# Cross attention's last batch in three parts, x of the next stage loaded early, stacks loaded one stage ahead, and self attention's sums one step ahead

## The chip, the cores and the metric

The kernel runs on one core of one Trainium2 chip. The metric is the device time of one launch in microseconds (us). Beside it stands the profile of one execution, taken by the hardware profiler. TensorE (PE; PEld is its weight load), VectorE (DVE), ScalarE (ACT), GpSimd (POOL) and SyncE (SP) are the engines; 16 DMA engines serve the queues of SP, ACT and POOL.

## The reference, cut to what matters

Six residual blocks, each behind a layer normalization, work on x of shape (8, 256, 512) in float32, that is 2048 rows of 512.

```
x = x + L0_attn(layernorm(x))                     # gated linear recurrence
x = x + L0_xattn(layernorm(x), ctx, mask, mask)   # cross attention, 16 heads of 16
x = x + L0_ffn(layernorm(x))                      # mixture, 8 experts, top 2, F = 256
x = x + L1_attn(layernorm(x))                     # causal self attention, 16 heads of 32
x = x + L1_xattn(layernorm(x), ctx, ctx)          # attention over channels
x = x + L1_ffn(layernorm(x))                      # mixture, 16 experts, top 2, and a shared one

def L0_xattn(target, source, target_mask, source_mask, ...):   # target (8, 256, 512): channels, t
    q, k, v = (W @ target or source + b).reshape(8, 16, 16, 512)
    mask = target_mask[:, :, :, None] * source_mask[:, :, None, :]
    dot = mask * (q.T @ k / sqrt(16)) - (1 - mask) * 1e6
    return (softmax(dot, axis=-1) * mask) @ v                  # (8, 16 * 16, 512)

def L0_ffn(x):
    p, idx = top_k(softmax(x @ router_w), 2)
    p = p / p.sum(-1)
    return sum over the two chosen experts e of p_e * (silu(x @ gate_e) * (x @ up_e)) @ down_e

def L1_attn(h):        # the axes of x are read as (sequence 8, batch 256, hidden 512)
    q, k, v = split((h @ w_qkv.T + b_qkv).reshape(8, 256, 16, 96), 3)
    return softmax(causal(q @ k.T / sqrt(32))) @ v, joined over heads, @ w_dense.T + b_dense
```

## The kernel before

The program is a row of stages, each a `Stage` with its own SBUF buffers and semaphores and a block in which every engine has its own instruction stream; a stage ends when all its engines are through. In order: `rg_lru`, `cross_project` (names xproj), `cross_attend` (xatt), `moe` for the first mixture (moe0), `self_attend` (sattn), `channel_attend` (cattn), `moe` for the second (moe1). Between the stages the rows travel through DRAM (x1 into the cross attention, x2 out of it), except that x stays in SBUF from moe0 into self attention and from channel attention into moe1.

**cross_project** loops over 8 batches. TensorE projects q, k and v of one batch (about 12 us a batch). ACT splits q and k into three bfloat16 parts each and stores them in `q_parts` and `k_parts` on its own queue. POOL multiplies v with its mask and, at the end of each batch, waits for its own multiplications and stores v in `v_aug` (L658, 1 MB a batch). Early in the stage POOL also stores the masks (`q_mask`, `k_mask`, nine DMAs). SP loads x and ctx of batch n + 2 when batch n is through. POOL's wait for all v stores and ACT's for all stores of parts end the stage.

**cross_attend** runs over 8 batches of 4 groups of 4 heads, 32 groups in all. A group works from one slot of three stacks: q and k (384 KB each, the bfloat16 parts one above the other, with mask rows, 48 KB of DMAs) and v (256 KB). `load` issues the nine DMAs of a slot on SP; of the 8 slots 6 are filled ahead (`LOADED`), each after POOL has set the constant rows of k. TensorE computes each score twice: once for the row maxima (L894, read by DVE at L968), three groups ahead (`AHEAD`), and once for the exponentials (L911, read by ACT), and multiplies with v (L903). So the stage begins with 48 maxima of three groups before the first exponential. ACT reads the result of a group out into `total`. For the softmax's denominators, a batch goes through DRAM: SP moves the sums of all four groups out of `total` into `den` (`spread_sums`, L814), DVE inverts them, SP stores them and loads them back broadcast over rows (`spread_inverses`, L825), the ratio is multiplied and added to x (POOL's `divide` and `add_residual`; DVE for the last batch, L995), and SP stores the result (`store_x`, L807). All of this happens one batch late, between the groups of the next; the last batch's comes after its last group, with nothing of this stage beside it.

**moe0.** SP loads the first two tiles of x, the identity, the other 14 tiles (4 MB in all), then the router's weights and constants, the weights of experts 0 to 2, and, by `prefetch`, 4.2 MB of weights of self attention; then the pad rows of `y_rows` and the results y. DVE normalizes lots of four tiles (`statistics` at L2079, `normalize`), TensorE transposes them (L1872) and scores them (L1883, L1891), ACT stores the normalized rows (L2006). DVE's first reduction of the routing (L2110) stands behind the last scores. After the routing come 8 experts of about five tiles each: POOL gathers rows, TensorE multiplies, DVE copies y from PSUM (L2217), SP stores it; when the tiles of expert e are stored SP loads expert e + 3.

**self_attend** has 16 steps of 128 rows. In step n TensorE computes scores, the next tile's q and k, the context, the next tile's v, transposes the context and the normalized x of tile n + 2 (L1205), and multiplies with the dense weights (L1264). DVE does, after the context, `normalize(n + 2)`: two sums of gathered expert rows into x, statistics, a wait for POOL's power and the scaling (L1323); then the bias of v, and at the end the residual addition (L1379), which has to be over before TensorE's q and k of the step after next reuse the bank. POOL gathers the expert rows of tile n + 4 (L1408) and adds the dense bias.

```
ctx = c_ps * inv                     # DVE, step n
normalize(n + 2, s)                  # 2 sums, bn_stats, bn_aggr, wait for rstd, tensor_scalar
bias_v(n + 1, 1 - s)
x[n] = x[n] + d_ps                   # behind TensorE's dense matmul
```

## Time and profile before

| | |
|---|---|
| time of three runs, median (lowest to highest) | 2017.03 us (2016.32 to 2018.35) |
| the profiled execution's own time | 2018.39 us |
| its span in the trace | 2016.7 us, 38177 instructions |
| TensorE busy, mean granted clock | 1759.1 us (87%), 0.933 |
| DVE, ACT, POOL busy | 972.0, 651.2, 472.8 us |
| DMA | 237.35 MB, mean 118 GB/s |

Busy time leaves out waits and the issuing of DMAs. A granted clock of 1.00 is TensorE's full speed. "PEq" or "SPq" in a row is an engine's sequencer, where DMAs are issued. A DMA share of 1.00 means 16 busy DMA engines; the records of a short window can pass it a little.

### The profile page before, as it was taken

How to read it: one execution, taken by the hardware profiler on the slowest of the kernel's cores; microseconds unless marked ns; L12 is line 12 of the kernel's file. 1: busy time of each engine (PE TensorE's matmuls, PEld its weight loads, DVE VectorE, ACT ScalarE, POOL GpSimd, SP SyncE). 2: the span in 40 equal slices, each digit the busy share in tenths (PEclk: the TensorE clock that was granted, in tenths of full speed). 3: DMA queues.
4: the chain of work that ended last, by engine and by line, in shares of the span. 5: the costliest groups of instructions: out<-in, count | busy, mean ns of one | idle time of the engine just before them, and what ended most of it. 6: DMA issues, size and time to landing. Idle time of an engine off the chain costs nothing. (4 is left out here: it accounts for less than half of the span.)

```text
span 2016.7 us, 38177 instructions
## 1 busy us (share of the span) xinstructions
PE 1759.1 (87%) x13196; PEld 1092.8 (54%) x13196; DVE 972.0 (48%) x1878; ACT 651.2 (32%) x1181; POOL 472.8 (23%) x583
## 2 busy tenths in 40 slices
PE   6994957999999914999969999978979999999987
PEld 5882431222222202888857767743444458888866
DVE  5566977888888534222225555535654211111111
ACT  3561331777777712322211111102221012222211
POOL 1001335244444401510011221100011112233332
PEclk9996985999999966999979999988979999999989
DMA  3014879677886248743121111104251036485652
GB/s 128 12 41 157 267 254 170 119 126 123 133 133 108 34 122 324 229 155 110 42 80 33 47 42 36 37 17 157 94 177 69 21 106 197 105 235 149 168 118 37
DMA packets 139573, 237.35 MB, mean 118 GB/s; under 512 B 24240, under 2 KB 70248, under 8 KB 138848
## 3 DMA queue, kind: packets, MB, share of 16 engines
q1 hardware_dynamic: 98848, 159.00, 30.7%
q0 software_dynamic: 21248, 51.89, 11.0%
q10 hardware_dynamic: 19392, 25.43, 3.5%
q8 instruction: 41, 0.67, 0.1%
q14 instruction: 44, 0.36, 0.1%
HBM read 166.04 MB, written 69.57 MB: 117 GB/s over the span
## 5 line engine op out<-in xcount | busy, mean ns | idle before, releaser
L1964 PEld LDWEIGHTS moe_gu_ps<-moe_xsT,moe_wgu 128*128 128x128 f32 (+1 forms) x3104 | 358.9, 187 | 44.7 <-issue 43.0
L1964 PE MATMUL moe_gu_ps<-moe_xsT,moe_wgu 128*128 128x128 f32 (+1 forms) x3104 | 361.8, 276 | 4.9 <-issue 4.0
L968 DVE TENSOR_REDUCE xatt_neg_max<-xatt_s_ps 128x1 f32<-128x512 f32 x512 | 318.5, 683 | 71.4 <-PE xatt_s_ps L894 71.0
L1027 ACT ACTIVATE xatt_probs<-xatt_s_ps 128x1024 f32<-128x1024 f32 x256 | 251.1, 1020 | 95.1 <-PE xatt_s_ps L911 95.0
L894 PE MATMUL xatt_s_ps<-xatt_k,xatt_q 102*128 102x512 bf16 x512 | 186.8, 406 | 34.4 <-DMA xatt_v<-v_aug 29.7
L2211 DVE TENSOR_TENSOR moe_act_t<-moe_gate,moe_gu_ps 128x128 f32<-128x128 f32 (+1 forms) x194 | 55.4, 287 | 283.5 <-ACT moe_gate L2039 283.5
L1972 PE MATMUL moe_y_ps<-moe_wd,moe_act_t 128*128 128x512 f32 (+1 forms) x388 | 182.4, 601 | 6.6 <-DVE moe_act_t L2211 6.6
L2039 ACT ACTIVATE moe_gate<-moe_gu_ps 128x128 f32<-128x128 f32 (+1 forms) x194 | 53.7, 277 | 389.7 <-PE moe_gu_ps L1964 389.6
L911 PE MATMUL xatt_s_ps<-xatt_q,xatt_k 105*128 105x512 bf16 x512 | 153.3, 382 | 0.8 <-ACT xatt_probs L1027 0.2
L894 PEld LDWEIGHTS xatt_s_ps<-xatt_k,xatt_q 102*128 102x128 bf16 x512 | 40.9, 98 | 197.1 <-DVE xatt_neg_max L968 116.2
L903 PE MATMUL xatt_out_ps<-xatt_probs,xatt_v 128*32 128x512 f32 x1024 | 136.4, 604 | 0.7 <-ACT xatt_probs L1027 0.7
L2262 POOL DMA_INDIRECT moe_ring<-moe_xn,moe_slot_token x92 | 88.8, 965 | 183.3 <-ACT moe_xs L2028 54.1
L1972 PEld LDWEIGHTS moe_y_ps<-moe_wd,moe_act_t 128*128 128x128 f32 (+1 forms) x388 | 68.6, 193 | 64.1 <-issue 38.9
L2275 POOL DMA_INDIRECT out<-moe_y,moe_slot_row x32 | 50.7, 1585 | 176.3 <-DVE moe_y L2219 86.7
L2219 DVE TENSOR_SCALAR moe_y<-moe_y_ps,moe_slot_weight 128x512 f32 x40 | 30.0, 750 | 119.8 <-PE moe_y_ps L1972 97.8
L1914 PE MATMUL moe_gu_ps<-moe_ring,moe_wgu 128*128 128x512 f32 (+1 forms) x192 | 85.0, 602 | 1.2 <-ACTq L2013 1.2
L911 PEld LDWEIGHTS xatt_s_ps<-xatt_q,xatt_k 105*128 105x128 bf16 x512 | 48.7, 99 | 64.2 <-ACT xatt_probs L1027 13.4
L1872 PE MATMUL moe_y_ps<-moe_ident,moe_ring 128*128 128x128 f32 x128 | 23.7, 346 | 51.7 <-DMA moe_rw<-in_moe_router 40.1
L1512 PE MATMUL cattn_s_ps<-cattn_xn,cattn_src 128*128 128x512 f32 x128 | 57.8, 606 | 12.2 <-DMA cattn_src<-in_ctx 12.2
L1408 POOL DMA_INDIRECT sattn_result<-y_rows,attn_pos x32 | 34.0, 1061 | 134.3 <-POOLq L53 126.4
L1215 PE MATMUL sattn_q_ps<-sattn_xT,attn_wq 128*128 128x128 f32 x512 | 63.9, 285 | 0.9 <-ACT sattn_xT L1288 0.9
L2028 ACT ACTIVATE moe_xs<-moe_ring 128x512 f32 (+1 forms) x81 | 50.3, 621 | 37.5 <-POOLq L2267 26.3
(262 smaller groups left out, 2461.0 us busy)
## 6 DMA issues: line engine op xcount, KB each, us to landing
moe_wd<-in_moe_w_down SPq DMA_DIRECT2D x24, 512.0 KB, 7.4
moe_wgu<-in_moe_w_gate SPq DMA_DIRECT2D x16, 704.0 KB, 4.7
moe_wgu<-in_moe_w_up SPq DMA_DIRECT2D x16, 704.0 KB, 6.9
y_rows<-moe_y SPq DMA_DIRECT2D x37, 256.0 KB, 2.3
v_aug<-xproj_v_out POOLq DMA_DIRECT2D x8, 1024.0 KB, 5.9
xatt_v<-v_aug SPq DMA_DIRECT2D x32, 256.0 KB
moe_xn<-moe_ring ACTq DMA_DIRECT2D x8, 1024.0 KB, 7.2
k_parts<-xproj_part ACTq DMA_DIRECT2D x16, 384.0 KB, 6.6
```

Of the source, the lines that this page charges most:

```text
L894: nc.tensor.matmul(s1_ps[:, s1_bank(g, job)], q[slot][0:MAX_ROW, h, t * P:(t + 1) * P], k[slot][0:MAX_ROW, h, :], start=True, stop=True).t ...
L903: mm = nc.tensor.matmul(out_ps[at, :], v[slot][:, t, at], probs[:, 2 * (t % 2) + h // 2, h % 2], start=(t == 0), stop=(t == S_TILES - 1), ...
L911: mm = nc.tensor.matmul(s2_ps[:, pair, r], k[slot][0:DEPTH, h, t * P:(t + 1) * P], q[slot][:, h, :], start=True, stop=True)
L968: nc.vector.tensor_reduce(neg_max[g % 2][:, j:j + 1], s1_ps[:, bank], AX.X, ALU.max, negate=True).then_inc(max_done, 1)
L1027: nc.scalar.activation(probs[:, u % 4], s2_ps[:, u % 2], ACT.Exp).then_inc(exp_done, 1)
L1215: mm = nc.tensor.matmul(out[:, m * P:(m + 1) * P], w[:, c, m * P:(m + 1) * P], xT[s][:, c], start=(c == 0), stop=(c == DC - 1))
L1512: mm = nc.tensor.matmul(s_ps[:, e], src[s][:, c, e * P:(e + 1) * P], xn[s][:, c], start=(c == 0), stop=(c == CC - 1))
L1914: mm = nc.tensor.matmul(gu_ps[0:size, 2 * (m % 2) + g], sgu[:, g, c, at:at + size], xT[:, c, b * BLK:(b + 1) * BLK], start=(c == 0), stop= ...
L1964: mm = nc.tensor.matmul(gu_ps[0:size, m, g * P:(g + 1) * P], wgu[s][:, g, c, at:at + size], xsT[:, c], start=(c == 0), stop=(c == DC - 1))
L1972: mm = nc.tensor.matmul(y_ps[:, 0], act_t[0:size, m], wd[s][0:size, m], start=(m == 0), stop=(m == FT - 1))
L2211: nc.vector.tensor_tensor(act_t[0:size, m], gate[0:size, m], gu_ps[0:size, m, P:2 * P], ALU.mult).then_inc(act_done, 1)
L2262: pool.indirect_dma_start(ring[:, at:at + D], None, xn_rows[:, :], bass.IndirectOffsetOnAxis(ap=slot_token[:, n:n + 1], axis=0)).then_inc( ...
```

## The change

The stages `cross_project` and `cross_attend` now run inside an inner stage "stacks", which holds three of the eight slots (class `Stacks`). In `cross_project` POOL sets their constant rows, SP loads them (27 DMAs) after the last load of inputs, and SP, not POOL, stores the masks and v. `cross_attend` begins with these three slots filled and loads slots 3 to 5.

The last batch of `cross_attend` is summed, inverted, multiplied, added and stored in three parts: groups 0 and 1, group 2, group 3. SP has the DMAs of parts 0 and 1, ACT those of part 2, and `inverses` has two more rows for the parts. x of moe0 stands in SBUF from ahead of the cross attention and is loaded from x2 in six DMAs during its last two batches; the last three follow the parts' stores and nothing in `cross_attend` waits for them. moe0 waits for all six before its statistics, and has no loads of x of its own.

The prefetch of self attention's weights moves from ahead of the pad rows to behind the last y store of expert 0. In self attention the sums and statistics of tile n + 3 stand at the end of step n, between the bias of v and the residual addition; after the context only the scaling is left; gathers are issued one tile further ahead, and POOL adds the bias ahead of its power.

```diff
@@ cross_project, sync
+                def store_v(n, s):
+                    sp.wait_ge(v_done, S_TILES + S_TILES * (n + 1))
+                    sp.sem_inc(v_seen, 1)
+                    sp.dma_start(v_aug[n].rearrange("g p n -> p g n"), ...).then_inc(v_stored[s], 16)
                 load(1, 1)
+                sp.wait_ge(m_step, 6)
+                (the mask stores that POOL had)
                 with sp.Fori(0, B // 2 - 1) as k:
                     for s in range(2):
...
                         load(2 * k + 2 + s, s)
+                        store_v(2 * k + s, s)
+                sp.wait_ge(m_stored, 16 * (len(RUNS) + PAIRS))
+                for t in range(STEPS):
+                    sp.wait_ge(p_stored[t], 1 + 16)
+                sp.wait_ge(v_stored[0], 16)
+                for slot in stacks_set:
+                    sp.wait_ge(slot, 1)
+                sp.sem_inc(sp_seen, 1)
+                for g in range(len(stacks.q)):
+                    stacks.load(sp, 0, g, g, q_parts, k_parts, q_mask, k_mask, v_aug)
+                for s in range(2):
+                    store_v(B - 2 + s, s)
+                for s in range(2):
+                    sp.wait_ge(v_stored[s], 16 * (B // 2))
@@ cross_attend
+        PARTS_AT = ((0, 2), (2, 3), (3, 4))
+        def spread_part(eng, i):
+            g0, g1 = PARTS_AT[i]
+            eng.wait_ge(den_set, len(PARTS_AT))
+            eng.wait_ge(out_read, 1 + GROUPS * (B - 1) + g1)
+            rows = ROW_TILE // GROUPS
+            for h in range(GROUP):
+                row = ROW_TILE * h + HD
+                eng.dma_start(den_part[i][ROW_TILE * h + rows * g0:ROW_TILE * h + rows * g1],
+                              total[1][row:row + 1, g0:g1].rearrange("p g (j c) -> p (g j) c", j=rows)).then_inc(part_sums[i], 16)
+        def spread_part_inverses(eng, i):
+            g0, g1 = PARTS_AT[i]
+            eng.wait_ge(last_inv, i + 1)
+            eng.dma_start(inverses[B - 1 + i].rearrange("h (j c) -> (h j) c", j=ROW_TILE), den_part[i][:]).then_inc(part_stored[i], 16)
+            eng.wait_ge(part_stored[i], 16)
+            eng.wait_ge(ratio_done, B)
+            for h in range(GROUP):
+                eng.dma_start(inv[ROW_TILE * h:ROW_TILE * h + HD, g0:g1],
+                              inverses[B - 1 + i, h:h + 1, g0 * D:g1 * D].to_broadcast(...)).then_inc(part_inv[i], 16)
+        def store_part(eng, i):
+            g0, g1 = PARTS_AT[i]
+            eng.wait_ge(part_x[i], 1)
+            for h in range(GROUP):
+                eng.dma_start(out_view[B - 1, h][:, g0:g1], x[1][ROW_TILE * h:ROW_TILE * h + HD, g0:g1]).then_inc(part_out[i], 16)
+        def next_rows(eng, p0, p1):
+            eng.dma_start(x_next[p0:p1], x_out[16 * p0:16 * p1].rearrange("(p r) t -> p r t", r=16)).then_inc(x_here, 16)
+        def next_part(eng, i):
+            g0, g1 = PARTS_AT[i]
+            eng.wait_ge(part_out[i], 16 * GROUP)
+            at = 16 * (B - 1)
+            next_rows(eng, at + GROUP * g0, at + GROUP * g1)
@@ cross_attend, sync, batch
+                        if known and b == B - 2 and g == 1:
+                            next_rows(sp, 0, 16 * (B - 3))
                         if g == 0:
                             spread_sums(b - 1, 1 - s)
                         if g == 1:
                             spread_inverses(b - 1)
+                    if known and b == B - 1:
+                        spread_part(sp, 0)
+                        spread_part_inverses(sp, 0)
                     if not first:
                         store_x(b - 1, 1 - s)
                         if not known or b + 1 < B:
                             sp.wait_ge(x_stored[1 - s], 8 * GROUP * (b + s))
+                            if known and b == B - 2:
+                                next_rows(sp, 16 * (B - 3), 16 * (B - 2))
                             load_x(b + 1, 1 - s)
...
                 by_batch(sp, batch, 2)
-                spread_sums(B - 1, 1)
-                spread_inverses(B - 1)
-                store_x(B - 1, 1)
+                spread_part(sp, 1)
+                sp.wait_ge(x_stored[0], 16 * GROUP * (B // 2))
+                next_rows(sp, 16 * (B - 2), 16 * (B - 1))
+                store_part(sp, 0)
+                spread_part_inverses(sp, 1)
+                next_part(sp, 0)
+                store_part(sp, 1)
+                next_part(sp, 1)
@@ cross_attend, vector: invert_part(i) and finish_part(i) do inverse and the last ratio for one part
+                invert_part(0)
+                finish_part(0)
+                invert_part(1)
+                invert_part(2)
+                finish_part(1)
+                finish_part(2)
@@ cross_attend, scalar
                 read_out(B - 1, 1, GROUPS - 1)
+                spread_part(act, 2)
+                spread_part_inverses(act, 2)
+                store_part(act, 2)
+                next_part(act, 2)
@@ self_attend, vector: prepare is normalize up to bn_aggr, normalize keeps the wait for rstd and tensor_scalar
                         bias_v(n + 1, 1 - s)
+                    if not isinstance(n, int) or n + 3 < STEPS:
+                        prepare(n + 3, 1 - s)
                     dve.wait_ge(based, n + 1)
                     dve.wait_ge(d_full, n + 1)
                     nc.vector.tensor_tensor(tile(n), tile(n), d_ps[:], ALU.add).then_inc(added, 1)
@@ self_attend, gpsimd
                 for n in range(STEPS):
-                    if n + FIRST < STEPS:
-                        power(n + FIRST, n % 2)
-                    if n + 4 < STEPS:
-                        gather(n + 4)
                     pool.wait_ge(xn_done, n + 1)
                     pool.sem_inc(xn_seen, 1)
                     nc.gpsimd.tensor_tensor(tile(n), tile(n), bd[:], ALU.add).then_inc(based, 1)
+                    if n + 3 < STEPS:
+                        power(n + 3, (n + 1) % 2)
+                    if n + 5 < STEPS:
+                        gather(n + 5)
@@ moe, sync
-                if x_in is not None:
-                    sp.dma_start(x_tiles[:, 0:2], x_rows[:, 0:2]).then_inc(x_in_tiles[0], 16)
                 sp.dma_start(ident[:], IDENT).then_inc(router_loaded, 16)
-                if x_in is not None:
-                    for i in range(1, NT // 2):
-                        sp.dma_start(x_tiles[:, 2 * i:2 * i + 2], x_rows[:, 2 * i:2 * i + 2]).then_inc(x_in_tiles[i], 16)
...
-                if prefetch is not None:
-                    prefetch(sp)
                 if by_slot is not None:
-                    for i in range((A - CERTAIN + 1) // 2):
-                        sp.wait_ge(x_in_tiles[i], 16)
+                    sp.wait_ge(*x_here)
...
+                        if e == 0:
+                            prefetch(sp)
                         if e + WSLOTS < E:
                             load_expert(e + WSLOTS)
```

## Rows read from the trace of the kernel before

**Rows 1.** The page: its first line.

```profile
span 2016.7 us, 38177 instructions
```

**Rows 2.** The chain that ended last: start us, length us, what.

```profile
1483.88 0.09 DVE moe_stats L2079
...
1491.42 11.01 DMA moe_xn<-moe_ring
...
1517.91 0.44 DVE moe_most L2110
```

**Rows 3.** Windows: start:end, length, PE PEld DVE ACT POOL, PEclk, DMA share, GB/s.

```profile
301.80:739.40 437.60, 393.47 (x2080) 111.74 (x2080) 329.03 (x536) 272.15 (x321) 175.00 (x249) 0.92 0.69 113
739.40:1028.40 289.00, 238.40 (x1650) 193.60 (x1650) 83.46 (x209) 81.37 (x177) 46.05 (x50) 0.91 0.50 169
```

**Rows 4.** Timeline, start of cross attention: start, length, engine, line, operation [idle before].

```profile
272.39 0.81 POOL L658 DMA_DIRECT2D v_aug<-xproj_v_out  x1 [0.74 <-POOL xproj_v_out L652]
...
301.79 0.36 SPq L850 DMA_DIRECT2D xatt_ident<-in_ident  x1
...
314.59 2.06 PE L894 MATMUL xatt_s_ps<-xatt_k,xatt_q 102*128 102x512 bf16 x4 [29.66 <-DMA xatt_v<-v_aug]
```

**Rows 5.** Timeline, end of cross attention to the first mixture's routing.

```profile
714.95 2.41 SPq L814 DMA_DIRECT2D xatt_den<-xatt_total  x4
...
721.09 1.73 SPq L825 DMA_DIRECT2D xatt_inv<-inverses  x4
...
727.59 2.49 DVE L995 TENSOR_TENSOR xatt_total<-xatt_total,xatt_inv 128x512 f32<-128x512 f32 x4 [8.09 <-DMA xatt_inv<-inverses]
...
732.52 2.66 SPq L807 DMA_DIRECT2D x<-xatt_x  x4
...
739.37 0.37 SPq L1795 DMA_DIRECT2D attn_x<-x  x1
...
743.08 1.29 DVE L2079 BATCH_NORM_STATS2 moe_stats<-attn_x 128x6 f32<-128x512 f32 x2 [2.91 <-DMA attn_x<-x]
...
754.39 4.42 PE L1872 MATMUL moe_y_ps<-moe_ident,moe_ring 128*128 128x128 f32 x20 [40.12 <-DMA moe_rw<-in_moe_router]
...
776.05 0.29 DVE L2110 TENSOR_REDUCE moe_most<-moe_r_ps 128x16 f32<-128x128 f32 x1 [9.67 <-PE moe_r_ps L1891]
```

**Rows 6.** TensorE's waits in self attention: sum us, count, longest.

```profile
PE sattn_xT_ps L1205 <- DVE sattn_xn L1323: 15.4, 14, 1.9
```

**Rows 7.** Windows as in rows 3, by DMA share and GB/s.

```profile
272.00:302.00 30.00, 11.78 (x37) 6.39 (x35) 19.25 (x34) 9.94 (x16) 8.78 (x14) 0.75 0.60 216
314.00:326.00 12.00, 10.73 (x20) 1.98 (x20) 10.60 (x18) 0.00 (x0) 7.29 (x5) 0.50 1.06 192
776.00:800.00 24.00, 2.93 (x38) 2.59 (x38) 16.90 (x42) 0.31 (x1) 2.94 (x3) 0.50 1.07 377
```

**Rows 8.** Issue to landing, in order: inverses (L825), result (L807), normalized rows (L2006).

```profile
DMA to landing us min/median/max: 3.0/4.2/5.6
...
DMA to landing us min/median/max: 2.9/3.7/5.4
...
DMA to landing us min/median/max: 4.3/7.2/11.0
```

**Rows 9.** Timeline, two copies of y in the first mixture.

```profile
849.06 0.69 DVE L2217 COPY moe_y<-moe_y_ps 128x512 f32 x1 [1.75 <-PE moe_y_ps L1972]
...
854.79 0.69 DVE L2217 COPY moe_y<-moe_y_ps 128x512 f32 x1 [1.75 <-PE moe_y_ps L1972]
```

**Rows 10.** Timeline, a step of self attention and the last step's dense matmul.

```profile
1147.22 0.66 PE L1205 MATMUL sattn_xT_ps<-sattn_ident,sattn_xn 128*128 128x128 f32 x4 [0.94 <-DVE sattn_xn L1323]
1147.71 3.60 PE L1264 MATMUL sattn_q_ps<-attn_wd,sattn_ctxT 128*128 128x512 f32 x8
1151.53 0.69 DVE L1379 TENSOR_TENSOR attn_x<-attn_x,sattn_q_ps 128x512 f32 x1 [3.77 <-PE sattn_q_ps L1264]
...
1337.86 3.70 PE L1264 MATMUL sattn_q_ps<-attn_wd,sattn_ctxT 128*128 128x512 f32 x8 [0.88 <-ACT sattn_ctxT L1297]
```

176 lines of the change are left out of this document (107 added, 69 removed).

## The prediction

> **What bounds the kernel now.** First the page: the profiled execution spans 2016.7 us [rows 1] and was timed at 2018.39 us, 1.36 above the median of 2017.03; the sum below is one of differences inside the span and is taken off the median. Then the chain of waits: it lies wholly in the second mixture [rows 2], which the change leaves as it is. So whatever is gained or lost earlier moves that chain as a block, and what counts is the length of each stage ahead of it. The windows by stage [rows 3] give cross attention 437.6 us with TensorE busy for 393 and the first mixture 289 with 238. TensorE is near full in the steady parts, so a gain has to come from stretches where it stands. Two such stretches and one wait in a loop are touched.
>
> The first stretch is the start of cross attention: the stage's first DMA is issued at 301.79, and TensorE's first matmul comes at 314.59, having waited 29.66 us for the last piece of the first stack [rows 4]. The second runs from the end of cross attention into the first mixture: sums issued at 714.95, inverses loaded back from 721.09, landed 727.59, result stored from 732.52, next stage at 739.37, its statistics from 743.08 when x has come, its first transposes at 754.39 after a wait for the router's weights, which stand behind 4 MB of x on SP's queue, and the routing from 776.05 [rows 5]. The wait is in every step of self attention: TensorE waits 15.4 us in 14 steps for the normalized tile [rows 6].
>
> **Part A, filled stacks.** The 27 DMAs of the first three stacks move from the head of cross attention to the last two batches of the projection, on SP's queue, which also takes over the stores of v and the mask stores from POOL. The mask stores (nine issues) come before the load of the third batch; that load has most of a batch of slack and I cost it at nothing. If SP issued at once and the transfers were free, TensorE would start as soon as the identity is there, some 2.5 us after the stage's start (an estimate, under the 3.7 that the first mixture's first 512 KB took from the stage's first issue to their use, 739.37 to 743.08 [rows 5]): 304.3 instead of 314.59, a gain of 10.3. That is the upper bound.
>
> But the transfers need engines. From 272 to 302 the 16 DMA engines are busy for a share of 0.60 [rows 7], and the loads can't be issued before the store of the sixth batch's v, issued at 272.39 [rows 4]. Demand in that window is 0.60 x 30 = 18.0 us. A stack has 2 x 384 KB of q and k, 48 KB of masks and 256 KB of v, 1.10 MB; three are 3.3 MB. Where stacks were loaded undisturbed the engines were saturated (1.06) at only 192 GB/s [rows 7], as against 377 for weights at the same share; so three stacks are 3.3 / 192 GB/s x 1.06 = 18.2 us of all engines. Together 36.2 / 1.06 = 34.1 us from 272: 306.1, where before the traffic was over near 300, some 1.5 ahead of 301.79. The stores of v of the last two batches are behind the stacks on the same queue and the stage can't end before them. I add 1 us for the last to land: the end slips by about 6.8, TensorE starts at 304.3 + 6.8 = 311.1, gain **3.5**. Lower bound: with a third less rate the loads take 27 us, the end slips by 16, and A loses 5. What follows the start is DVE's 48 row maxima, unchanged; the loads of the next stacks have 27 issues fewer ahead of them.
>
> The rule that DMAs from SP, ACT and POOL all run on the same 16 engines and interleave, so that another issuing engine saves only issue time (the Trainium skill, DMA: Bandwidth & Descriptors, Issuing engines are not separate DMA queues), speaks against this part. Shares that stop at 1.06 and 1.07 for loads as unlike as stacks and weights [rows 7] agree with it; by it A is 3.5, without it 10.3.
>
> **Part B, the last batch in three parts, and x.** Parts 0 and 1 (groups 0 to 2) are summed, inverted and stored while the last group runs or while part 2's small DMAs travel; SP has their issues, ACT those of part 2, so part 2 isn't queued behind them. I cost them at nothing; cover is the time from 714.95 to the end, and if SP ran late it would be `store_part(1)` that ends the stage instead. Part 2 goes step by step. Sums from 714.95 and inverses to DRAM: four and one DMAs as before, loads back from 721.09. Loads: a quarter of 512 KB; the last of four is issued about 1.3 us after the first and I give it 2.6, under the least of 3.0 us that the larger loads took [rows 8]: landed 725.0 instead of 727.59. Ratio and sum: two operations instead of eight, so of 727.59 to 732.5 some 1.4 are left: store from 726.4. Store: four issues (the last 1.5 after the first, as their 2.66 us in all suggest), 2.9 to land (the least [rows 8]): 730.9. Then the load of the last rows of x is issued, 0.4, and the stage ends without waiting for it. The end of a stage took 739.37 - 732.52 - 1.5 - 3.7 = 1.6; the new inner stage for the stacks adds a second end with nothing to wait for, which I put at half of that, 0.8: start at 733.7, x landed about 734.4. DVE's statistics start at 734.4 instead of 743.08.
>
> Now the routing: 776.05 - 743.08 = 33.0 us. With x in place DVE doesn't wait for the later tiles and TensorE doesn't wait for the router, but the order normalize, transpose, copy, score remains. The second mixture, which has x in SBUF, is the measure: 1483.88 to 1517.91 = 34.0, of which 11.0 was a store of the normalized rows beside other loads [rows 2]; the least that such a store took is 4.3 [rows 8], and the first mixture's are alone, so 27.3. I take 28.5: routing at 762.9, **13.1** earlier. Bounds: no shorter landings (5.6 and 5.4, the largest [rows 8]), 3 us of lateness on SP and 3 in the routing: 13.1 - 3.0 - 2.5 - 6 = 1.6 at worst; 27.3 and 1 us in the landings give 15.
>
> The fixed cost of about 2 us per DMA that doesn't shrink with size (the Trainium skill, DMA: Bandwidth & Descriptors, Anatomy of one DMA) would leave less to splitting: 512 KB against 128 KB is then 0.9 us, not 2.6, and the sum 1.7 less. The rows show 3.0 to 5.6 for one size and don't decide.
>
> The 2.6 MB of early x (batches 0 to 4) is issued by SP in batch 6 ahead of the inverses of batch 5: at 377 GB/s 7 us, in which POOL stands in `divide` with the next group's maxima behind it on its queue. Those are placed two groups ahead, and a group takes under 437.6 / 32 = 13.7 us, so I cost it at nothing.
>
> **Part C, self attention's weights after expert 0.** They leave the queue ahead of the pad rows; expert 0's start isn't gated by them but by the routing and six gathers. In their new place 4.2 MB and expert 3's 1.57 MB go ahead of the next y store: 5.8 MB / 377 GB/s = 15.3 us. DVE's second copy after that needs the store, 2 x 5.73 us [rows 9] after it is issued, and the store itself comes a tile after expert 0's last: 17.2 us. **0**, and -13 if all went at 192 GB/s (30 us).
>
> **Part D, early sums.** DVE's two sums and statistics of tile n+3 go to the end of step n, so in step n+1 only one `tensor_scalar` stands between the context and the transposes of x. TensorE now waits 0.94 us and starts the transposes, and 0.49 later the dense matmuls: 1.43 after the context's transposes. The last step, which has no transposes of x, shows the next limit: 0.88, ScalarE's copies of the context [rows 10]. So 0.55 a step; 12 steps are like this and two wait 1.9, 0.95 more: 14 x 0.55 + 2 x 0.95 = **9.6**. Bounds: 4 if the x transposes' 0.66 comes on top of the 0.88 after all, 15.4 if all of the wait goes.
>
> **Sum.** 3.5 + 13.1 + 0 + 9.6 = 26.2; 2017.0 - 26.2 = **1991 us**.
>
> **Rivals.**
> - *The engines have room for the stacks.* For: 0.60 share leaves 12 us. Against: 18 us are wanted. A = 10.3: 1984. Chance 0.20.
> - *The tail hardly shortens.* Landings stay at what whole batches took, or SP is late with part 1. For: four DMAs a step remain, and there are more of them. B = 6: 1998. Chance 0.22.
> - *A large transfer in front of a small one.* The weights hold up y stores, or x the inverses of batch 5, and TensorE stands 8 to 15 us: about 2003. Against: the slack above. Chance 0.09.
> - *Slower.* The early sums delay the residual addition. DVE works in order, and TensorE's next query matmuls reuse the PSUM bank that this addition reads, so a late addition stops TensorE in every step. For it: the sums now stand between the bias of v and the addition, where DVE idles 3.77 us [rows 10], and two sums and statistics over 512 columns at about the addition's 0.69, with three handovers, are some 2.9; gathers that land late would wait in that place too. Against: 0.9 is left, and the gathers are issued two steps ahead. It decides where D eats the 16.6 of A and B and 4 more, -20.6 in 14 steps or 1.5 a step; since TensorE gives up 0.55, the sums would have to overrun by 2.0 and take 5.8, twice the estimate. With 6.1 it is 2025. Chance 0.03.
> - *Nothing arrives*: each start earlier, each wait refilled: 2015 to 2019. Chance 0.03.
>
> The forecast has 0.43. Its own range is 1987 to 1995; the range for 8 in 10 takes in the stack and tail rivals, 1981 to 2003. Faster by over 0.2% (4 us, about what a measurement of this kernel tells from no change): 0.94; within: 0.03; slower: 0.03.
>
> **What would show it.** A: v stores of the last two batches landing late, first matmul of cross attention under 10 us after the stage's start. B: the stage's end 5 to 6 us nearer to the last read-out, no wait of TensorE for the router's weights. C: no idle time of TensorE in experts 1 and 2. D: TensorE's wait for the normalized tile gone, one for ScalarE's context copies in its place, steps of 18.3 instead of 18.9. I am wrong if the end of the projection doesn't move, or moves by over 12; if the routing starts less than 9 us nearer to the last read-out; or if a step stays at 18.9.

## The result and the profile after

The changed kernel took 2011.93 us (median of 13 runs, 2008.76 to 2014.42) against 2018.44 of the kernel before, timed beside it: ratio 0.9964, 95% interval 0.9956 to 0.9971. It is faster by about 7 us where 26 were forecast, and it lies outside the stated range of 1981 to 2003. The profiled execution spans 2012.6 us, 4.1 less than [rows 1]; at 2014.42 us it was the slowest of the 13, so the profile shows less of the gain than the median. The page's first line:

```profile
span 2012.6 us, 38236 instructions
```

The windows by stage (columns as in [rows 3]: cross attention, first mixture, self attention):

```profile
307.30:738.20 430.90, 393.31 (x2080) 111.77 (x2080) 333.07 (x543) 271.99 (x321) 169.95 (x246) 0.93 0.71 117
738.20:1028.10 289.90, 242.80 (x1650) 196.70 (x1650) 82.99 (x209) 81.42 (x177) 46.18 (x50) 0.90 0.46 154
1028.10:1358.60 330.50, 299.28 (x5504) 220.29 (x5504) 157.85 (x259) 42.71 (x151) 63.94 (x80) 0.95 0.14 41
```

Against [rows 3] cross attention is 6.7 us shorter and the first mixture, whose loads of x are gone, 0.9 longer. Cut at events instead of at the ends of stages, the 4.1 us split so:

| from ... to | before | after | gained | forecast |
|---|---|---|---|---|
| start ... last read-out of cross attention (A) | 714.33 | 707.95 | 6.4 | 3.5 |
| last read-out ... routing of the first mixture (B) | 61.72 | 63.56 | -1.8 | 13.1 |
| routing ... start of self attention (C) | 252.30 | 256.58 | -4.3 | 0 |
| self attention (D) | 333.42 | 330.47 | 2.9 | 9.6 |
| the rest | 654.93 | 654.04 | 0.9 | 0 |

Of the 22.1 us that are missing against the forecast, B has 14.9, D 6.7 and C 4.3; A and the rest gave 3.8 more.

**A.** The timeline of the changed kernel at the start of cross attention, to be laid beside [rows 4]:

```profile
286.79 15.58 SPq L570 DMA_DIRECT2D v_aug<-xproj_v_out  x2
...
307.32 0.36 SPq L945 DMA_DIRECT2D xatt_ident<-in_ident  x1
...
309.29 2.08 PE L994 MATMUL xatt_s_ps<-stacks_k,stacks_q 102*128 102x512 bf16 x4 [24.49 <-DMA xatt_ident<-in_ident]
```

The projection ends 5.5 us later (6.8 forecast; the stage's first DMA is issued at 307.32 instead of 301.79), and TensorE starts 2.0 us after the stage, as soon as the identity is in.

**B.** The timeline from the last read-out to the routing, beside [rows 5]:

```profile
707.95 0.60 ACT L1130 ACTIVATE xatt_total<-xatt_out_ps 128x512 f32<-128x512 f32 x1 [1.19 <-PE xatt_out_ps L1003]
708.63 3.08 ACTq L849 DMA_DIRECT2D xatt_den_part<-xatt_total  x4
...
710.80 0.51 SPq L873 DMA_DIRECT2D attn_x<-x  x1
...
717.63 0.55 DVE L1094 RECIPROCAL xatt_den_part<-xatt_den_part 128x64 f32<-128x64 f32 x1 [4.92 <-DMA xatt_den_part<-xatt_total]
...
720.12 1.75 ACTq L861 DMA_DIRECT2D xatt_inv<-inverses  x4
...
727.76 0.69 DVE L1105 TENSOR_TENSOR xatt_total<-xatt_total,xatt_inv 128x512 f32<-128x512 f32 x1 [4.08 <-DMA xatt_inv<-inverses]
...
729.21 5.40 ACTq L869 DMA_DIRECT2D x<-xatt_x  x4
...
736.28 0.28 ACTq L873 DMA_DIRECT2D attn_x<-x  x1
...
742.81 2.48 DVE L2201 BATCH_NORM_STATS2 moe_stats<-attn_x 128x6 f32<-128x512 f32 x4 [3.78 <-DMA attn_x<-x]
...
771.51 0.29 DVE L2232 TENSOR_REDUCE moe_most<-moe_r_ps 128x16 f32<-128x128 f32 x1 [9.39 <-PE moe_r_ps L2012]
```

A quarter of the batch goes through each step more slowly than the whole batch did in the kernel before. Sums to their use: 9.0 us (3.7 before). Inverses: 7.6 (6.5). Store, first issue to the load behind it: 7.1, with four issues that take 5.4. The last 128 KB of x: 6.5. From the read-out to the statistics it is 34.9 us instead of 28.75. Only the routing behind it is as forecast: 28.7 (28.5 forecast, 33.0 before; 28.0 to 30.9 in the runs below that keep early x). Between 710.8 and 742.8 stand four loads of x (L873). The trace's packet records show what they are: one packet of 32 KB for each partition, 16 packets for batch 6, 8 for part 0, 4 for part 1 and 4 for part 2, each of which keeps its DMA engine for 2.6 to 3.9 us.

**C.** The timeline of the first mixture around the end of expert 0, beside [rows 9]:

```profile
831.24 0.34 SPq L1964 DMA_DIRECT2D y_rows<-moe_y  x1
...
831.80 0.40 SPq L1235 DMA_DIRECT2D attn_wq<-in_attn_wq  x1
...
835.82 5.23 SPq L1900 DMA_DIRECT2D moe_wgu<-in_moe_w_gate  x1
...
841.09 1.86 SPq L1901 DMA_DIRECT2D moe_wgu<-in_moe_w_up  x1
...
843.00 4.45 SPq L1903 DMA_DIRECT2D moe_wd<-in_moe_w_down  x1
...
849.09 0.69 DVE L2339 COPY moe_y<-moe_y_ps 128x512 f32 x1 [8.70 <-SPq L1962]
849.23 12.96 SPq L1964 DMA_DIRECT2D y_rows<-moe_y  x4
```

Issuing a DMA can hold SP for a long time: issues that take 0.4 us elsewhere take 5.23, 1.86 and 4.45 here, and SP is held from 831.80 to 847.45. DVE's copy at 849.09 waits for SP itself (L1962, the release of the y buffer), and comes 12.67 us after the one ahead of it instead of 5.73. The copies behind it stay 6.9 us late.

**D.** TensorE's waits in self attention (beside [rows 6]), and the timeline of a step (beside [rows 10]):

```profile
PE sattn_q_ps L1385 <- ACT sattn_ctxT L1418: 7.9, 16, 0.9
```

```profile
1146.12 3.70 PE L1385 MATMUL sattn_q_ps<-attn_wd,sattn_ctxT 128*128 128x512 f32 x8 [0.44 <-ACT sattn_ctxT L1418]
...
1149.37 1.00 POOL L1537 DMA_INDIRECT sattn_result<-y_rows,attn_pos  x1 [0.19 <-issue]
1149.76 1.82 PE L1355 MATMUL sattn_s_ps<-sattn_k,sattn_q 32*32 32x32 f32 x128
...
1150.67 0.95 POOL L1537 DMA_INDIRECT sattn_result<-y_rows,attn_pos  x1 [0.31 <-issue]
...
1151.51 3.84 PE L1336 MATMUL sattn_q_ps<-sattn_xT,attn_wq 128*128 128x128 f32 x32
```

The wait of 0.94 us for the normalized tile is gone and one of 0.44 for ScalarE's copies is there, as forecast; yet the dense matmul comes back every 18.96 us, not sooner than the 18.88 of before. The scores ahead of the query matmuls take 1.82 us where a step without gathers has 1.29. Windows of 0.2 us (TensorE busy with the count of matmuls, clock, DMA share, GB/s) show the stops by the count, which falls from 47 to 15:

```profile
1150.30:1150.50 0.20, 0.20 (x47) 1.00 0.00 0
...
1150.70:1150.90 0.20, 0.19 (x19) 1.00 0.00 0
...
1151.10:1151.30 0.20, 0.13 (x15) 1.00 0.62 82
```

In the records of single matmuls these are two gaps, 0.20 and 0.27 us (behind 1150.60 and 1151.04 in this step), in 11 steps, just those in which POOL still has a tile to gather; the last steps, which gather nothing, have none and take 18.42 us.

### The profile page after: what moved, and what is told of

It reads as the page before. It is cut to its first block and busy times, and to the rows that moved or that the text cites. A ratio compares the mean times of both kernels' runs of the same rounds, so it can differ in the third digit from the quotient of the medians.

```text
span 2012.6 us, 38236 instructions
## 1 busy us (share of the span) xinstructions
PE 1766.9 (88%) x13196; PEld 1098.2 (55%) x13196; DVE 978.0 (49%) x1885; ACT 649.2 (32%) x1181; POOL 456.3 (23%) x566
## 5 line engine op out<-in xcount | busy, mean ns | idle before, releaser
L2093 PE MATMUL moe_y_ps<-moe_wd,moe_act_t 128*128 128x512 f32 (+1 forms) x388 | 183.1, 603 | 10.3 <-DVE moe_act_t L2333 10.3
L994 PE MATMUL xatt_s_ps<-xatt_k,xatt_q 102*128 102x512 bf16 x320 | 110.4, 386 | 1.5 <-DVE xatt_neg_max L1068 0.5
L994 PE MATMUL xatt_s_ps<-stacks_k,stacks_q 102*128 102x512 bf16 x192 | 76.3, 440 | 26.8 <-DMA xatt_ident<-in_ident 24.5
L1011 PE MATMUL xatt_s_ps<-xatt_q,xatt_k 105*128 105x512 bf16 x320 | 94.6, 379 | 0.8 <-ACT xatt_probs L1144 0.2
L1003 PE MATMUL xatt_out_ps<-xatt_probs,xatt_v 128*32 128x512 f32 x640 | 85.2, 604 | 0.7 <-ACT xatt_probs L1144 0.7
L994 PEld LDWEIGHTS xatt_s_ps<-xatt_k,xatt_q 102*128 102x128 bf16 x320 | 25.0, 97 | 98.1 <-DVE xatt_neg_max L1068 64.7
L1385 PE MATMUL sattn_q_ps<-attn_wd,sattn_ctxT 128*128 128x512 f32 x128 | 62.3, 631 | 7.9 <-ACT sattn_ctxT L1418 7.9
L994 PEld LDWEIGHTS xatt_s_ps<-stacks_k,stacks_q 102*128 102x128 bf16 x192 | 15.9, 99 | 92.7 <-DVE xatt_neg_max L1068 50.4
```

The costliest lines, as they stand in the source:

```text
L994: nc.tensor.matmul(s1_ps[:, s1_bank(g, job)], q[slot][0:MAX_ROW, h, t * P:(t + 1) * P], k[slot][0:MAX_ROW, h, :], start=True, stop=True).t ...
L1003: mm = nc.tensor.matmul(out_ps[at, :], v[slot][:, t, at], probs[:, 2 * (t % 2) + h // 2, h % 2], start=(t == 0), stop=(t == S_TILES - 1), ...
L1011: mm = nc.tensor.matmul(s2_ps[:, pair, r], k[slot][0:DEPTH, h, t * P:(t + 1) * P], q[slot][:, h, :], start=True, stop=True)
L1385: mm = nc.tensor.matmul(d_ps[:], ctxT[:, c], wd[:, c], start=(c == 0), stop=(c == DC - 1))
L2093: mm = nc.tensor.matmul(y_ps[:, 0], act_t[0:size, m], wd[s][0:size, m], start=(m == 0), stop=(m == FT - 1))
```

## The experiments

All times are medians, all ratios are to the kernel before, timed beside each run on the same chip.

| run | us | ratio (95%) | read-out to statistics | statistics to routing | routing to self attention | self attention |
|---|---|---|---|---|---|---|
| before | | 1 | 28.75 | 32.97 | 252.3 | 333.4 |
| changed | 2011.93 | 0.9964 (0.9956 to 0.9971) | 34.86 | 28.70 | 256.6 | 330.5 |
| 1 smaller packets | 2011.72 | 0.9972 (0.9962 to 0.9982) | 33.98 | 28.03 | 256.4 | 330.8 |
| 2 prefetch back | 2009.40 | 0.9961 (0.9947 to 0.9974) | 34.53 | 30.88 | 253.0 | 330.3 |
| 3 prefetch split | 2004.46 | 0.9938 (0.9925 to 0.9952) | 31.87 | 28.85 | 249.6 | 330.6 |
| 4 gather after scores | 2003.62 | 0.9937 (0.9923 to 0.9950) | 32.53 | 28.85 | 255.4 | 324.2 |
| 5 = 3 and 4 | 2002.44 | 0.9911 (0.9897 to 0.9924) | 35.56 | 28.85 | 249.4 | 324.2 |
| 6 = 5, tail whole | 1996.85 | 0.9896 (0.9880 to 0.9911) | 31.27 | 28.29 | 248.8 | 323.6 |
| 7 = 5, two parts | 1993.38 | 0.9875 (0.9860 to 0.9890) | 29.79 | 28.59 | 248.3 | 322.7 |
| 8 = 5, tail and x as before | 2000.09 | 0.9907 (0.9892 to 0.9922) | 29.48 | 32.28 | 249.2 | 324.3 |
| 9 = 7, x held | 2001.07 | 0.9915 (0.9901 to 0.9930) | 32.83 | 30.78 | 249.9 | 324.4 |
| 10 = 5, x held | 2001.36 | 0.9924 (0.9910 to 0.9937) | 35.85 | 28.35 | 248.5 | 323.8 |
| 11 none filled | 2015.36 | 0.9990 (0.9981 to 0.9999) | 35.07 | 30.58 | 255.0 | 329.8 |
| 12 before, gather in scores | 2035.62 | 1.0090 (1.0075 to 1.0106) | 28.64 | 32.92 | 253.2 | 354.1 |
| 13 = 5, x spread | 1986.73 | 0.9844 (0.9831 to 0.9857) | 21.29 | 28.77 | 249.7 | 324.1 |
| 14 = 7, x spread | 1986.80 | 0.9844 (0.9829 to 0.9860) | 19.84 | 30.75 | 249.5 | 323.9 |

The four columns on the right are from one profiled execution each. The tail of the same code varies there by 3.7 us (34.86, 34.53, 31.87, 32.53 and 35.56 in the changed kernel and runs 2 to 5), so a difference of two or three us in that column alone proves nothing.

**Run 1, packets of 1 KB for x** (in the changed kernel).

```diff
-            eng.dma_start(x_next[p0:p1], x_out[16 * p0:16 * p1].rearrange("(p r) t -> p r t", r=16)).then_inc(x_here, 16)
+            rows = x_out[16 * p0:16 * p1].rearrange("(p r) t -> p r t", r=16)
+            for h in range(2):
+                half = slice(h * D // 2, (h + 1) * D // 2)
+                eng.dma_start(x_next[p0:p1, :, half], rows[:, :, half]).then_inc(x_here, 16)
```

> Theory: the early loads of x travel as packets of 32 KB, one per partition, and each holds its DMA engine for 2.6 to 3.9 us in the trace of the changed kernel; the small transfers of the last part stand behind them, and the last load of x, 4 packets on 4 engines, takes 6.5 us. With each load cut in two halves of the columns the packets are 1 KB. Then the sums of part 2 land within 4 us of their issue instead of 9, the inverses in 4 to 5 instead of 7.6, the last x in 3 to 4 instead of 6.5; the way from the last read-out to the statistics of the first mixture falls from 34.9 us to 21 to 25, and the time from 2012 to about 2001. Rival: the parts themselves are the cost (twelve more small DMAs, ACT's queue slow at issuing): the way stays above 32 us and the time above 2009.

Half of it came. The timeline of its part 2:

```profile
711.55 0.55 DVE L1097 RECIPROCAL xatt_den_part<-xatt_den_part 128x64 f32<-128x64 f32 x1
...
718.03 1.75 ACTq L861 DMA_DIRECT2D xatt_inv<-inverses  x4
...
729.36 1.48 ACTq L876 DMA_DIRECT2D attn_x<-x  x2
...
740.39 2.47 DVE L2204 BATCH_NORM_STATS2 moe_stats<-attn_x 128x6 f32<-128x512 f32 x4 [6.82 <-DMA attn_x<-x]
```

The sums are used 4.5 us after their issue at 707.09 instead of 9.0. But the inverses' way to DRAM and back to the next issue now takes 5.6 us (712.39 to 718.03; 1.6 in the changed kernel), and the last rows of x take 11.0 instead of 6.5. The packets of 1 KB took 0.16 us in the median, where packets of that size of the mixture's weights took 0.05. The rows of parts 1 and 2 came in 256 packets of 1 KB from 729.93 to 738.98, 29 GB/s for 256 KB. So the size of the packets was not the cost, only one way in which it reached the others; the theory fell.

**Runs 2 and 3, the prefetch.** Run 2 puts `prefetch(sp)` back ahead of the pad rows. Run 3:

```diff
-    def load(self, sp):
-        for dst, src in zip(self.sb, self.dram):
+    def load(self, sp, e):
+        for dst, src in ((self.sb[e], self.dram[e]),):
...
-                        if e == 0:
-                            prefetch(sp)
+                        if e < 4:
+                            prefetch(sp, e)
```

> The prefetch of self attention's weights is put back ahead of the pad rows, all else as changed. Theory: in its new place SP is held for 15.7 us by issuing 5.8 MB of weights, and DVE's second copy of y after it, which needs SP's release, comes 6.9 us late; put back, the two waits of DVE on SP (8.7 and 6.5 us) vanish, but the first rows of expert 0 come 2.4 us later again, as in the kernel before: 4.5 us faster than the changed kernel, about 2007.5. Rival: the first mixture lost its 4.3 us to a lower clock or to the earlier start, not to SP: no change, 2011 to 2013, and both waits turn up in another place.

> One of the four weights of self attention is prefetched after each of the experts 0 to 3, all else as changed. Theory (SP held by issuing): 1.05 MB and the next expert's 1.57 MB are 2.6 MB, some 7 us of issuing, under the 10.3 us until DVE needs SP's release: no wait of DVE on SP is left and the first rows of expert 0 stay 2.4 us early: 6.9 us faster than the changed kernel, about 2005. Rival (not SP): 2011 to 2013.

In both, no copy of DVE comes late for SP any more. From the routing to self attention run 2 takes 253.0 us, 3.5 less than the changed kernel (4.5 forecast), and run 3 takes 249.6, 7.0 less (6.9 forecast). By the ratio run 3 is 5 us faster than the changed kernel; of run 2 the ratio alone says nothing, its interval spans no gain and 5 us. The timeline of run 3 after expert 0:

```profile
827.46 0.40 SPq L1235 DMA_DIRECT2D attn_wq<-in_attn_wq  x1
...
829.27 2.87 SPq L1903 DMA_DIRECT2D moe_wd<-in_moe_w_down  x1
...
837.80 0.69 DVE L2339 COPY moe_y<-moe_y_ps 128x512 f32 x1 [1.75 <-PE moe_y_ps L2093]
```

SP is held 4.7 us, and the copy waits for TensorE again.

**Run 4, the gather after the scores.**

```diff
                     if n + 5 < STEPS:
+                        pool.wait_ge(s_full, n + 2)
+                        pool.sem_inc(xn_seen, 1)
                         gather(n + 5)
```

> In self attention POOL waits for the scores of step n + 1 before it issues the gather of tile n + 5, all else as changed. Theory: the gather issued during the 128 score matmuls stops TensorE's issuing twice for 0.2 and 0.27 us in each of 11 steps; past the scores the gaps vanish and the first steps become as long as the last ones: 18.42 us instead of 18.96, 11 to 12 steps, 6 us faster than the changed kernel, about 2006. Rival: the gaps come from the early sums of DVE or the residual addition beside the scores, not from the gather: steps stay at 18.96, 2011 to 2013.

```profile
1138.30 3.70 PE L1385 MATMUL sattn_q_ps<-attn_wd,sattn_ctxT 128*128 128x512 f32 x8 [0.44 <-ACT sattn_ctxT L1418]
...
1141.93 1.29 PE L1355 MATMUL sattn_s_ps<-sattn_k,sattn_q 32*32 32x32 f32 x128
...
1144.14 1.00 POOL L1537 DMA_INDIRECT sattn_result<-y_rows,attn_pos  x1 [2.79 <-PE sattn_s_ps L1355]
...
1156.72 3.70 PE L1385 MATMUL sattn_q_ps<-attn_wd,sattn_ctxT 128*128 128x512 f32 x8 [0.44 <-ACT sattn_ctxT L1418]
```

Steps of 18.42 us throughout, scores of 1.29, no gaps. Self attention takes 324.2 us, 9.2 less than before: all that part D had been forecast to give but 0.4. The ratio is 5 us below the changed kernel's, where 6 were forecast.

**Run 12, the other way round**: the kernel before, with `pool.wait_ge(d_full, n + 1)` ahead of the gather, and the gather behind the addition of the dense bias.

> The kernel before, changed in one place: POOL's gather of self attention waits for the dense matmuls, so that it is issued during the next step's scores instead of during the dense matmuls. Theory (a gather issued during the 128 score matmuls stops TensorE's issuing): two gaps of 0.2 to 0.3 us come up in the scores of 11 or 12 steps, the step grows from 18.88 to about 19.4, the time by 5 to 6 us to 2023. Rival (the gaps of the changed kernel belong to the early sums): steps of 18.9, no change.

```profile
1152.12 1.25 POOL L1424 TENSOR_TENSOR attn_x<-attn_x,sattn_bd 128x512 f32<-128x512 f32 x1
1152.18 1.49 DVE L1323 TENSOR_SCALAR sattn_xn<-attn_x,sattn_mean_var,sattn_rstd 128x512 f32 x1 [0.95 <-POOL sattn_rstd L1400]
...
1157.74 1.52 PE L1234 MATMUL sattn_s_ps<-sattn_k,sattn_q 32*32 32x32 f32 x128
...
1158.73 1.00 POOL L1408 DMA_INDIRECT sattn_result<-y_rows,attn_pos  x1 [5.36 <-PE sattn_q_ps L1264]
```

One gap of 0.19 to 0.21 us comes up in each of 12 steps, where the first gather is issued (1158.72 in this step, the gather's record starts at 1158.73); the second gather comes after the scores. So the gather stops TensorE's row of small matmuls without any early sums beside it. The size was forecast badly, 18 us instead of 5 to 6, for reasons that have nothing to do with gaps: the order in POOL had changed too, its addition of the bias now ran beside DVE's scaling, and that took 1.49 us, where the kernel before took 0.55 for it in a step without that overlap. TensorE waits twice as long for the tile: of the 1.2 us by which most of these steps grew, 0.95 are this wait and 0.23 the gap. In three steps the granted clock of TensorE also fell just after this wait, to 0.50, the lower of its two levels, for 3.4 us, and they took up to 1.7 us more. The kernel before has the overlap too, in its two steps without gathers (scalings of 1.49 and 1.48 us at 1297.71 and 1317.52): those are the two waits of 1.9 us that the prediction counted.

**Run 5, both repairs.**

> The changed kernel with the prefetch split over experts 0 to 3 and the gather after the scores. They stand in different stages, so the gains should add: 2017.3 times 0.9938 and 0.9937 is 1992 by the ratios to the kernel before, 1997 by adding 6.9 and 6 us to the changed kernel's 0.9964. Against it: one of them moves something that the other needs, and it stays near 2003.

They add as far as the profile goes (249.4 and 324.2 us); the ratio is 5 us below the changed kernel for each and 11 for both. The lower forecast, 1992, counted the changed kernel's own gain twice; the other, a ratio of 0.990, lies inside the interval. What is left is the tail.

**Runs 6 to 10, the tail.** Run 6 has `PARTS_AT = ((0, 4),)`, all on SP, with SP's tail below. Run 7 has `((0, 2), (2, 4))`, part 1 on ACT, and SP's `next_rows` and `next_part(0)` behind `sp.wait_ge(part_inv[1], 16 * GROUP)`. Run 8 has the tail and the loads of x of the kernel before.

```diff
+                spread_part(sp, 0)
+                spread_part_inverses(sp, 0)
+                sp.wait_ge(part_inv[0], 16 * GROUP)
...
+                next_rows(sp, 16 * (B - 2), 16 * (B - 1))
+                store_part(sp, 0)
+                next_part(sp, 0)
```

> As the one with both repairs, but the last batch of cross attention is again finished in one part on SP, and the loads of x of the last two batches wait until the inverses have landed; x stays loaded early. Theory: the parts bring nothing, since their small transfers are in each other's way and behind the loads of x, and what is gained is the routing's 4 us alone. Then the last read-out to the first statistics takes 28 to 31 us instead of 32 to 35, and the time is 1 to 4 us below the run with both repairs. Rival (parts help): it takes 5 us more than with three parts, and the time rises.

> As the one with both repairs, but two parts, groups 0 and 1 on SP and groups 2 and 3 on ACT, with the loads of x of the last two batches held until the last inverses have landed. Theory (transfers in each other's way): with fewer of them in the last 30 us each small one takes what whole batches took before or less: sums 4, inverses 5 to 6, store 4.5 us, then 5 to 6 us for the rows of x; last read-out to statistics 25 to 29 us, 4 to 8 us below the run with both repairs. Rival (ACT's queue is the slow one): 32 us and more.

> As the one with both repairs, but the last batch and the loads of x for the first mixture as in the kernel before. Theory: parts and early x together gave nothing, 61.7 us from the last read-out to the routing before against 60.7 to 63.6 in the runs of the changed tail: the same time as the run with both repairs within 2 us. Rival (they gave something that the profiled execution hid): 5 us or more slower.

Run 8 says that three parts and early x together are worth nothing: 0.9907 against 0.9911, intervals one over the other. Run 6 says that the routing's 4 us are to be had without parts (28.3 instead of 32.3 us); its ratio alone can't be told from run 5's. Run 7 is the fastest here with the rows of x in their own order, 0.9875 (0.9860 to 0.9890), about 25 us below the kernel before and, as forecast, 7 below run 5, though its tail of 29.8 us is longer than the 25 to 29 forecast. Its timeline shows what still stood there:

```profile
717.97 7.71 ACTq L869 DMA_DIRECT2D x<-xatt_x  x4
...
727.81 0.31 ACTq L873 DMA_DIRECT2D attn_x<-x  x1
...
734.49 2.47 DVE L2197 BATCH_NORM_STATS2 moe_stats<-attn_x 128x6 f32<-128x512 f32 x4 [3.93 <-DMA attn_x<-x]
```

Runs 9 and 10 hold SP's loads of x until the last part is stored (`sp.wait_ge(part_out[1], 16 * GROUP)` in run 7's place, `part_out[2]` with three parts).

> As the run with two parts, but SP's loads of x (batch 6 and part 0) wait until the last part's rows have been stored, not only until its inverses are in. Theory (packets of 32 KB hold the DMA engines for 3 to 4 us, and small transfers and ACT's issuing stand behind them): the four stores of the last part are issued in 1.8 us instead of 7.7 and land 2 to 3 us later; then 32 packets come for 16 engines, 6 to 8 us. Last read-out to statistics 25 to 27 us instead of 29.8, time 3 to 5 us below the run with two parts. Rival: the issue of 7.7 us on ACT has another cause and stays; no gain, and the later loads of x cost 3 us more.

> As the run with both repairs (three parts), but all loads of x of the last two batches that SP issues wait until part 2 has been stored. Theory (the loads of x were in the way, not the number of parts): sums of part 2 land in 4 to 5 us instead of 9, its inverses in 4 to 5 instead of 7.5, its store in 4.5; last read-out to statistics 25 to 28 us instead of 35.6, time 7 to 10 us below the run with both repairs. Rival (the parts' small transfers are in each other's way): 31 us and more.

```profile
718.99 1.77 ACTq L869 DMA_DIRECT2D x<-xatt_x  x4
722.55 0.76 SPq L873 DMA_DIRECT2D attn_x<-x  x2
...
738.66 2.47 DVE L2197 BATCH_NORM_STATS2 moe_stats<-attn_x 128x6 f32<-128x512 f32 x4 [12.93 <-DMA attn_x<-x]
```

Both missed: run 9 is 8 us slower than run 7, run 10 no faster than run 5. The small transfers did become quick: four issues in 1.77 us instead of 7.71 in run 9 (above), and in run 10 sums used 4.4 us after their issue and inverses 4.1 (6.5 for the whole batch in the kernel before). But the loads of x then take 16 us for 1 MB (722.55 to 738.66), in which the packet records show rounds of 32 KB packets one behind the other, 4.7 us each after the first. The loads can't be put out of the way; they are long.

**Runs 13 and 14, the same bytes onto more partitions.** Everything behind the loads is computed on permuted rows, and nothing puts them back in order: these two runs time the loads and are not yet kernels that give the reference's result.

```diff
+            j, end = 16 * p0, 16 * p1
+            if end - j >= P:
+                eng.dma_start(x_next[:, j // P:end // P], x_out[j:end].rearrange("(g p) t -> p g t", p=P)).then_inc(x_here, 16)
+            else:
+                eng.dma_start(x_next[j % P:j % P + end - j, j // P], x_out[j:end]).then_inc(x_here, 16)
```

> As the run with both repairs (three parts), but the early loads of x put their rows on as many partitions as there are: 128 rows on 128 partitions, 64 rows of a part on 64, in packets of 2 KB, instead of 16 rows of 2 KB on each partition. The same bytes from the same places; the rows of x stand in another order than the stages behind expect, so everything behind is computed on permuted rows. Theory (many bytes on few partitions are slow whatever the packet: 2.6 to 4.9 us for 32 KB in one packet, 0.16 us instead of 0.05 for 1 KB): sums of part 2 land in 4, inverses in 4 to 5, store in 4.5, rows of x in 2 to 3 us; last read-out to statistics 21 to 24 us instead of 35.6, and the time 11 to 14 us below the run with both repairs. Rival (it is not where the rows go, but that they are loaded then at all): 32 us and more.

> As the run with two parts, with the loads of x spread over the partitions in the same way (rows permuted, as there). Theory: the last four stores are issued in 1.8 us instead of 7.7 and the last rows of x land in 2 to 3 us instead of 6.7: last read-out to statistics 21 to 23 us instead of 29.8, time 6 to 9 us below the run with two parts. Rival: 28 us and more.

```profile
714.36 0.55 DVE L1098 RECIPROCAL xatt_den_part<-xatt_den_part 128x64 f32<-128x64 f32 x1 [2.53 <-DMA xatt_den_part<-xatt_total]
...
717.48 1.75 ACTq L861 DMA_DIRECT2D xatt_inv<-inverses  x4
...
720.95 0.69 DVE L1109 TENSOR_TENSOR xatt_total<-xatt_total,xatt_inv 128x512 f32<-128x512 f32 x1 [0.94 <-DMA xatt_inv<-inverses]
...
722.40 2.00 ACTq L869 DMA_DIRECT2D x<-xatt_x  x4
...
726.52 0.62 ACTq L877 DMA_DIRECT2D attn_x<-x  x1
...
729.78 2.47 DVE L2207 BATCH_NORM_STATS2 moe_stats<-attn_x 128x6 f32<-128x512 f32 x4
```

In run 13 the sums are used after 5.2 us, the inverses after 3.5, four stores issue in 2.0, the last rows of x are in 3.3 us after their issue, and the read-out to the statistics takes 21.3 us with the same three parts, the same DMAs and the same bytes. That is 14 less than run 5 in the profile and 0.9844 against 0.9911 in time. Run 14 comes to 19.8 against run 7's 29.8, and to 0.9844 against 0.9875. With the rows spread, two parts and three take the same time.

**Run 11, no filled stacks**: `Stacks(ss, range(0))` in the changed kernel.

> The changed kernel with no stack filled ahead (the inner stage holds none), so that all six are loaded at the head of cross attention again; SP keeps the stores of v and masks. Theory: the filled stacks gave the 5 to 6 us that the first matmul came earlier in the changed kernel, so it starts at 313 to 315 us again and the time is 2017 to 2019, no faster than the kernel before. Rival (most of the start's gain was the stores of v on SP, or the loads slow down elsewhere): 2012 to 2014.

0.9990 against 0.9964: the filled stacks are worth 5 us by the ratios, and by their intervals some 3 to 8. TensorE's first matmul in cross attention lies at 306.2 to 309.8 in the 13 profiles with filled stacks, and at 314.59, 313.12 and 311.04 in the three without. The last of these is run 11, which was forecast at 313 to 315: it lies between the theory and its rival. Its projection ends sooner than in either profile of the old order (first DMA of the next stage at 298.49, against 301.79 and, in run 12, 300.08), and its last read-out comes at 708.98, 5.4 us ahead of the kernel before and only 1.0 behind the changed kernel's profile (0.5 to 4.5 behind the 13 with filled stacks). So the move of the stores of v and of the masks from POOL to SP seems to give something by itself. Single profiles don't settle how the gain divides.

## Why the prediction was wrong, step by step

**A, right in mechanism, too low in size.** 3.5 forecast, 6.4 measured in the profile for the whole of A and 5 by run 11 for the filled stacks alone, inside the bounds of -5 and 10.3. The prediction had no term for the stores that SP took over, and run 11 suggests that a part of the gain is theirs. The end of the projection slipped by 5.5 us (6.8 forecast) since the stacks had to share the engines with it; the rule of the Trainium skill (DMA: Bandwidth & Descriptors, Issuing engines are not separate DMA queues) was on the right side here. The rival that the engines have room for the stacks (10.3) is out.

**B, the step that failed.** It put the loads of x that travel beside the last part at nothing: it weighed those of batches 0 to 4, had no term for those of batch 6 and of parts 0 and 1, and gave the last one 3.5 us (730.9 to 734.4), all but 0.7 of it under the end of the stage. Batches 0 to 4 did cost nothing: from the first matmul to the last read-out run 8, without them, takes 399.0 us, and the 13 profiles with them 397.9 to 399.0. Forecast from the sums' issue to the statistics: 19.45 us. Measured: 708.63 to 742.81, 34.2. I priced x by its bytes, at 377 GB/s, a rate that [rows 7] show for weights that go to 128 partitions. Batch rows of x go 16 to a partition, so the 512 KB of a batch lie on 16 partitions and the last part's 128 KB on 4, and each load is only as many packets of 32 KB as it has partitions. Runs 13 and 14 settle that this was it: spread, the tail takes 21.3 and 19.8 us, the forecast's length (20.1), and from the last read-out to the routing run 13 takes 50.1 us, 11.7 less than the kernel before where 13.1 were forecast. The last load took 6.5 us itself, and while the others were under way a part's sums, inverses and stores cost what whole batches had cost and more. That smaller transfers are shorter was not the mistake: without those loads in the way part 2's inverses were used 4.1 (run 10) and 3.5 us (run 13) after their issue instead of 6.5. That is 2.4 and 3.0 less, near the 2.6 that I took and not the 0.9 of the prediction's other estimate. The rival in which the tail hardly shortens had the outcome, but neither of its reasons was this one.

A rule of the Trainium skill states the partitions' side of it (SBUF — State Buffer, Door 1: The DMA port swizzle): bandwidth goes with how many of 16 ports a transfer's partitions reach, and partitions 0 to 3 alone got 27.6 GB/s at 1 MiB. The trace agrees in kind: the longest of the four packets that bring 128 KB to four partitions took 3.7 us, 35 GB/s for the four, against 377 for weights; in the rounds of 4.7 us of run 9, 32 KB on each of eight partitions, it is 28 GB/s for four of them.

Packets of 1 KB came to 29 GB/s on eight partitions (run 1), no more. What stays open is how much of it is the partitions and how much the number of packets under way at once, which changes with them: 4 packets for 4 partitions ran beside each other, 16 for 16.

**C, the cover was mis-sized.** The 15.3 us for 5.8 MB were near (SP was held 15.65). But I took the y store's transfer for what DVE waits for, and its cover as 17.2 us. It waits for SP's release of the buffer, which SP gives only when it has issued everything ahead of it, and the copy that needs it is due 5.73 us after that of 836.42, 10.3 after the first prefetch was issued. 6.9 us of stall less the 2.4 us by which expert 0 came earlier, and 0.2 elsewhere, are the 4.3 lost. The rival of a large transfer ahead of a small one, at 8 to 15 us, named it; runs 2 and 3 show it, and run 3 the repair.

**D, right in mechanism, and then spent again.** The steps became 0.46 us shorter (0.55 forecast) wherever POOL doesn't gather beside the scores: in the last steps of the changed kernel and in all of run 4. What the prediction had at nothing, without a reason, is where the gathers go when POOL's order changes. Before, they were issued at 1146.77 and 1148.34 in a step whose dense matmuls start at 1147.71 [rows 10]; after, at 1149.37 and 1150.67, just ahead of the scores and during them, and there they cost 0.54 us in each of 11 steps. The rival in which the residual addition is late didn't happen: DVE still waits 1.77 us for it.

The signs I had named for the failure were the right ones to look at: a routing less than 9 us nearer to the last read-out (it was 1.8 farther), idle TensorE in expert 1, and steps that stay at 18.9.

## What to carry to other kernels

Price a load by the partitions it lands on, not only by its bytes: here 128 KB on 4 partitions took 6.5 us from issue to use, where 512 KB on 128 partitions took 3.7 [rows 5], and such loads stood in front of everything small. When work is moved on a queue, list what the queue releases behind it and when that is due, and what the moved work will now run beside; two of the three losses here were of that kind, and each was mended with a few lines. Runs that undo or repair one part at a time showed the parts' worth (the filled stacks about 5 us; B as it stood nothing; C and D, once mended, 2.7 and 9.2) where the whole showed 7.

## What the runs showed of the hardware that was not expected

- A gather issued by POOL during a row of 128 small score matmuls stops TensorE's issuing for 0.20 and 0.27 us (11 steps of the changed kernel; once 0.2 us in 12 steps of run 12; not at all in run 4). By what way it does so no run shows.
- Issuing a DMA on SP or ACT took 0.38 us in the median of the changed kernel, and up to 5.2 us (SP, weights, 835.82) and 4.1 us (ACT, a store behind the loads of x, 729.57) with much under way; what stands behind it on that engine waits as long.
- DVE's scaling of a 128x512 tile took 1.49 us instead of 0.55 beside an addition on POOL (run 12). The Trainium skill states why (SBUF — State Buffer, Who interferes with whom): a `tensor_scalar` can run in a mode that needs the pair of ports which VectorE shares with GpSimd, and then whichever of the two comes second is blocked. The trace agrees: the addition began at 1152.12, 0.06 us ahead of the scaling, and took no longer than its 1.25 to 1.3 us elsewhere.
